# Attention gate on eight cores: seventeen weight additions moved behind the first own pair's scores, and that pair's direct contexts two steps behind their scores

## Chip, cores and metric

The kernel runs on the 8 cores of one Trainium2 chip, all with the same program. Each core takes one half of the output tokens of one of the four images and is given that image's tokens turned so that its own half comes first. The metric is the device time of the slowest core in microseconds.

## The reference, cut to what matters

Each image has 256 channels and 64 x 64 = 4096 tokens. Channels are normalised for each token, all pairs of tokens are scored, and the softmax of the scores weights the tokens. The context is averaged over tokens for a small gate (two layers), which scales the context that is added to the input.

```python
B, C, H, W = x.shape                      # 4, 256, 64, 64
x_norm = (x - mu) * jax.lax.rsqrt(var + EPS)
x_flat = x_norm.reshape(B, C, H * W)
correlation = jnp.einsum('bcn,bcm->bnm', x_flat, x_flat)
attn = jax.nn.softmax(correlation, axis=-1)
context = jnp.einsum('bcm,bnm->bcn', x_flat, attn).reshape(B, C, H, W)
s = jnp.mean(context + x, axis=(2, 3))
h = jax.nn.relu(s @ w1.T + b1)
cw = jax.nn.sigmoid(h @ w2.T + b2)
out = x + gamma * (context * cw[:, :, None, None])
```

## The kernel before

The tokens are cut into 8 blocks of 512, of which blocks 0 to 3 are the core's own, and into 32 rows of 128. A tile is the 128 x 512 scores of one row against one block. `tile_order` writes down 168 score tiles by hand, and every engine walks through that list, one step `k` a tile:

- Steps 0 to 127 ("other"): the 16 rows that are not the core's own against all 8 blocks, two rows at a time, so 16 tiles make a group (`PER_GROUP`). Tiles of the own blocks also go into the context. For every one of these tiles ScalarE makes the exponents by row into a ring, `store`, of 18 slots, and VectorE later adds them, scaled, into `weight` (`add_weight`, L919). The addition of tile k-17 (`W_LAG` is 17) is made in step k; the last of the 128 therefore fall in steps 128 to 144. `row_sums(7)` (L904, L906), which gives the scales of the last group, falls in step 128.
- Steps 128 to 151 (`PAIR0` on): six pairs of own blocks, four tiles each. The scores of a pair serve twice. As a *direct* tile they go through the same path as any: VectorE subtracts the shift (`sub`, L862), ScalarE makes the exponents in float16 and float32 (L715, L720), VectorE takes the low part (L870), and TensorE multiplies with the tokens (`context`, L1154). As a *flip* they are needed transposed: ScalarE makes a second set of exponents into `fold_src` and `fold_f32`, which lie in `keep` (`fold_exps`, L703 and L706), VectorE takes their low part (`fold_low_part`, L882), and SyncE sends each tile through a DMA transpose into `fold_dst` (L503). TensorE's `folded_context` (L1171) of a pair waits for all four transposes of the pair. The low parts of tile k are taken in step k+1.
- Steps 152 to 167: the own blocks against themselves, then the sums, the gate and the output.

Both the scores and the context of a tile are six matmuls over 512 columns (two halves of the channels by three products of high and low parts). GpSimd sends the exponents of each tile that goes into a context to an adding DMA into `zsum` (L581). TensorE, which works strictly in its program's order, has four banks for scores. A context of an "other" tile stands `LAG` = 4 steps behind its scores. The contexts of pair p stand at steps 132+4p and 133+4p (direct, two a step) and 134+4p and 135+4p (flips, two a step). `add_context` (L899) on VectorE takes up a finished accumulation one step later.

VectorE's order within a step is: `sub` of tile k, low part and fold low part of tile k-1, `add_context`, `add_weight`, `row_sums`, `low_weight`. Once all weight additions are through, `weight` is split in two float16 halves (`high_weight` on ScalarE, L725, `low_weight` on VectorE, L979), one block a step from `CAST0` = 144 on, for `weight_columns` on TensorE (L1214) in step 153.

Of the kernel before, what the change touches and what calls it, by code (L numbers as in the profile page):

```python
# [18 lines left out]
TPB = BLK // P  # L19
RING = 4  # L20
EXPONENTS = 2
LAG = 4
# [96 lines left out]
def attention_gate_kernel(nc, xt, xq, gamma, w1t, b1, w2t, b2, out):  # L119
# [16 lines left out]
    others = [tile for tile in tiles if tile.o is not None]  # L136
    keeping = {tile.k: n for n, tile in enumerate(tile for tile in tiles if tile.kept)}
    OTHERS = len(others)
    PER_GROUP = GROUP * NB
    GROUPS = OTHERS // PER_GROUP  # L140
    OWN0 = TILES - QB * TPB
    OWN_ACC0 = len(accs) - QB
    PAIR0 = others[-1].k + 1
    PAIRS = len(pairs)
    FOLDS = PAIRS * TPB
    CAST0 = PAIR0 + PER_GROUP
    turns = [[p for p in range(PAIRS) if pairs[p][0] == i] for i in range(QB)]
    assert FOLDS == OWN0 - PAIR0
    ZF = sum(1 for own in turns if own)
# [1 line left out]
    BY_ACT = 3  # L151
    EXP_SLOTS = PER_GROUP + 2
    W_LAG = PER_GROUP + 1


    Z_LATE = 3
# [10 lines left out]
    at_step = {}  # L167
    for tile in by_v:
        if tile.pair is None:
            at_step.setdefault(tile.k + LAG, []).append(tile)  # L170
        else:
            at_step.setdefault(PAIR0 + (tile.pair + 1) * TPB + tile.t // 2, []).append(tile)
    for tile in flips:
# [7 lines left out]
    with ExitStack() as ctx:  # L181
# [210 lines left out]
        def prepares(tile):  # L392

            if tile.o is None or tile.o >= PER_GROUP or tile.t:
                return 0
            i = tile.o // GROUP + BY_ACT
            return i if i < NB else 0
# [48 lines left out]
        def cols(blk):  # L446
            return slice(blk * BLK, (blk + 1) * BLK)
# [156 lines left out]
        def _(act):  # L604
# [22 lines left out]
            def row_of_x():  # L627
                act.wait_ge(xs_ps, 1)
                nc.scalar.copy(x_row[:], ps[0:1, SUM_BANK, :].rearrange("p (t c) -> p t c", t=CH)).then_inc(xrow_done, 1)
# [92 lines left out]
            def high_weight(j):  # L722

                act.wait_ge(w_done, OTHERS)
                nc.scalar.copy(wh[:, cols(j)], weight[:, cols(j)]).then_inc(wh_cast, 1)  # L725

            for tile in tiles:
# [6 lines left out]
                if tile.kind == "other":  # L734
# [4 lines left out]
                    if tile.o == PER_GROUP // 2 - 1:  # L739
                        row_of_x()  # L740
                if 0 <= tile.k - CAST0 < NB:
                    high_weight(tile.k - CAST0)
                if tile.k == OWN0 + 2:
# [14 lines left out]
        def _(dve):  # L758
# [96 lines left out]
            def sub(tile):  # L855

                dve.wait_ge(s_ready, tile.k + 1)
                if tile.o is not None and tile.o < PER_GROUP and tile.t == 0:
                    dve.wait_ge(*((shift_across[tile.blk - 1], 16) if tile.blk else (shift_done, 1)))
                if tile.v >= EXPONENTS:  # L860
                    dve.wait_ge(e_done, tile.v - EXPONENTS + 1)
                nc.vector.scalar_tensor_tensor(t_ring[:, tile.v % EXPONENTS, :], ps[:, tile.bank, :], float(2.0 ** (-2 * XS)),  # L862
                                               shift[:, cols(tile.blk)], ALU.mult, ALU.subtract).then_inc(sub_done, 1)

            def low_part(v):

                dve.wait_ge(e_done, v + 1)
                if v >= RING:
                    dve.wait_ge(*used(v - RING))
                nc.vector.tensor_tensor(el_ring[:, v % RING, :], exponents(v), eh_ring[:, v % RING, :],  # L870
                                        ALU.subtract).then_inc(el_done, 1)

            def fold_biases():

                dve.wait_ge(wide_done, QB)
                nc.vector.tensor_scalar(fold_bias, s_wide[:, :, :, 0], -1.0, None, ALU.mult).then_inc(fold_ready, 1)

            def fold_low_part(tile):

                n = folded(tile)  # L880
                dve.wait_ge(fold_exp, n + 1)
                nc.vector.tensor_tensor(fold_src[:, tile.t, 1, :], fold_f32[:, n % 2, :], fold_src[:, tile.t, 0, :],  # L882
                                        ALU.subtract).then_inc(fold_low, 1)
# [17 lines left out]
            def row_sums(g):  # L901

                dve.wait_ge(row_exp, (g + 1) * PER_GROUP)
                nc.vector.tensor_reduce(z_row[:, g % 2, :], z_part[:, g % 2], AX.X, ALU.add).then_inc(zrow_done, 1)  # L904
                dve.wait_ge(zrow_done, g + 1)
                nc.vector.reciprocal(rz_row[:, g % 2, :], z_row[:, g % 2, :]).then_inc(rzrow_done, 1)  # L906
                dve.wait_ge(rzrow_done, g + 1)

            def add_weight(tile):

                g = tile.o // PER_GROUP
                to = weight[:, cols(tile.blk)]
                frm = store[:, tile.o % EXP_SLOTS, :]
                if tile.o:
                    dve.wait_ge(w_done, tile.o)
                if g == 0 and tile.t == 0:
                    nc.vector.tensor_scalar(to, frm, rz_row[:, 0, 0:1], None, ALU.mult).then_inc(w_done, 1)
                else:
                    nc.vector.scalar_tensor_tensor(to, frm, rz_row[:, g % 2, tile.t:tile.t + 1], to, ALU.mult, ALU.add  # L919
                                                   ).then_inc(w_done, 1)  # L920

            def whole_sums(i):

                for s in range(Z_COPIES):
                    dve.wait_ge(*added(newest[i, s]))
                nc.vector.tensor_tensor(zsum[:, 0, cols(i)], zsum[:, 0, cols(i)], zsum[:, 1, cols(i)], ALU.add
                                        ).then_inc(zt_done, 1)
# [56 lines left out]
            for k in range(TILES + LAG + 2):  # L984
                tile = tiles[k] if k < TILES else None
                if tile is not None and tile.v is not None:
                    sub(tile)
                after = k - LAG - OWN0
                if after >= TPB - 1 and after % TPB == TPB - 1 and after // TPB < QB - 1:
                    whole_sums(after // TPB)  # L990
                if after == QB * TPB - 5:
                    whole_sums(QB - 1)
                if waiting is not None:
                    low_part(waiting.v)
                    if waiting.pair is not None:
                        fold_low_part(waiting)
                waiting = tile if tile is not None and tile.v is not None else None
                for done in at_step.get(k - 1, ()):
                    if done.last and done is not by_v[-1]:
                        add_context(done)  # L1000
                if k == PER_GROUP // 2:
                    fold_biases()
                if 0 <= k - OWN0 < ZF:
                    fold_sums(k - OWN0)
                if tile is not None and prepares(tile):
                    normalise(prepares(tile))
                w = tile.o if tile is not None and tile.o is not None else k - PAIR0 + OTHERS
                if 0 <= w - W_LAG < OTHERS:
                    add_weight(others[w - W_LAG])
                if w % PER_GROUP == 0 and 1 <= w // PER_GROUP <= GROUPS:  # L1010
                    row_sums(w // PER_GROUP - 1)
                if 0 <= k - 1 - CAST0 < NB:
                    low_weight(k - 1 - CAST0)
                if k == OWN0 + 3:
                    dve.wait_ge(wh_done, 1)
                    nc.vector.tensor_tensor(w_pair[:, :, 1], ps[:, SIDE, W_COL:W_COL + NT], w_pair[:, :, 0], ALU.subtract
                                            ).then_inc(wp_done, 1)
                if k == OWN0 + TPB + CH:

                    dve.wait_ge(o_ps, 1)  # L1020
                    nc.vector.tensor_reduce(osum[:], ps[:, SIDE, 0:2 * CH].rearrange("p (k a) -> p k a", k=CH),
                                            AX.X, ALU.add).then_inc(gchain, 1)
                    dve.wait_ge(row_in, 16 * CH)
                    nc.vector.tensor_reduce(xsum[:], x_part[:], AX.X, ALU.add).then_inc(xsum_done, 1)
                    dve.wait_ge(gchain, 1)
                    dve.wait_ge(xsum_done, 1)
                    nc.vector.scalar_tensor_tensor(base[:], osum[:], float(2.0 ** -XS), xsum[:], ALU.mult, ALU.add
                                                   ).then_inc(gchain, 1)
                if after >= TPB and after % TPB == 0 and after // TPB <= QB - 1:
                    own_sums(after // TPB - 1)  # L1030
                if after == QB * TPB - 3:
                    own_sums(QB - 1)
                if after > TPB and after % TPB == 2 and after // TPB <= QB - 1:
                    normalise_context(after // TPB - 1)
# [309 lines left out]
```

## Time and profile before

| what | value |
|---|---|
| median of 3 runs (lowest, highest) | 424.35 us (423.59, 424.58) |
| the profiled execution's own time | 424.6 us |
| its span on the slowest core, core 0 | 422.8 us |
| spans of the eight cores | 419.6 to 422.8 us |
| mean granted TensorE clock, core 0 (all cores) | 0.979 (0.976 to 0.983) |
| TensorE busy on core 0 | 389.6 us, 92% |
| cores whose granted clock fell to 0.5 between 276 and 284 us | 1, 4, 6, 7 |
| VectorE busy | 345.3 us, 82% |
| ScalarE busy | 275.5 us, 65% |

Busy time overlaps between engines; the idle time of an engine costs only where nothing else sets the end. The profiled execution takes 1.8 us more than its span, which is what lies around the first and the last instruction. All times of the trace below are microseconds from the start of core 0's span unless another core is named.

### The profile page before, as it was taken

The page shows a single profiled execution, that of the slowest core. Times are in us where ns is not written, and L with a number is a line of the kernel's source. Part 1 is how long each engine was busy: PE and PEld are TensorE (multiplying, and loading weights), DVE is VectorE, ACT ScalarE, POOL GpSimd, SP SyncE. Part 2 cuts the span into 40 slices and gives each one's busy share as a digit, 9 for nine tenths or more (in the row PEclk, how much of TensorE's full clock was granted, in tenths as well). Part 3 has the DMA queues.
Part 4 walks back from the last instruction along what each step waited for, and adds up shares of the span by engine and source line. Part 5 has one row for each costly group of instructions (what it writes and reads, how often), then busy time and mean ns, then how long its engine had stood idle before and what let it go on. Part 6 is the DMA issues. An engine that isn't in the chain of part 4 may idle for free.

```text
span 422.8 us, 6715 instructions; the slowest of 8 cores (419.6 to 422.8 us)
## 1 busy us (share of the span) xinstructions
PE 389.6 (92%) x2114; PEld 188.8 (45%) x2114; DVE 345.3 (82%) x602; ACT 275.5 (65%) x619; POOL 115.6 (27%) x155
## 2 busy tenths in 40 slices
PE   4776999999999999999999999869999999999980
PEld 0132345445445455455454545334444445565550
DVE  3979576788989889999999999977887885548895
ACT  1767486877887786877877776866567674345500
POOL 3786331222213122313132222322122122132100
PEclk9997999999999999999999999999999999999995
DMA  7857322442534444444453535798997976955306
GB/s 221 228 87 140 74 52 50 71 79 51 94 58 76 75 76 74 75 77 77 74 90 62 99 56 94 136 146 145 134 148 130 138 143 119 238 102 91 61 0 199
DMA packets 59462, 43.71 MB, mean 103 GB/s; under 512 B 44897, under 2 KB 44961, under 8 KB 59426
## 3 DMA queue, kind: packets, MB, share of 16 engines
q0 software_dynamic: 13392, 24.39, 35.0%
q1 hardware_dynamic: 46034, 18.89, 21.1%
q8 instruction: 17, 0.28, 0.3%
q14 instruction: 19, 0.16, 0.1%
HBM read 6.43 MB, written 2.10 MB: 20 GB/s over the span
## 4 chain that ended last, share of the span: by engine, by line
PE 63%; DVE 15%; issue 8%; ACT 4%; DMA 4%; POOL 2%; SPq 2%; DVEq 0%; ACTq 0%; POOLq 0%
PE ps L1129 30%; PE ps L1154 21%; PE ps L1171 7%; DVE cacc L899 4%; DVE weight L919 3%; ACT e_ring L720 2%; DVE t_ring L862 2%; DMA store<-xt 2%; PE ps L1135 1%; DVE el_ring L870 1%; DMA keep<-keep 1%; DVE store L1058 1%; POOL xTl L569 1%; DMA xl<-xTl 1%; PE ps L1189 1%
## 5 line engine op out<-in xcount | busy, mean ns | idle before, releaser
L581 POOL DMA_DIRECT2D zsum<-e_ring x93 | 81.2, 873 | 257.2 <-ACT e_ring L720 243.4
L862 DVE SCALAR_TENSOR_TENSOR t_ring<-ps,shift 128x512 f32<-128x512 f32 x104 | 71.5, 688 | 52.3 <-PE ps L1129 42.6
L1129 PE MATMUL ps<-xh 128*128 128x512 f16 (+3 forms) x288 | 105.2, 366 | 5.3 <-DMA xl<-xTl 3.8
L674 ACT ACTIVATE store<-ps,nbias 128x512 f32<-128x512 f32 x128 | 86.4, 677 | 31.5 <-DVE weight L919 29.0
L1129 PE MATMUL ps<-xh,xl 128*128 128x512 f16 (+3 forms) x288 | 105.2, 366 | 0.0
L1129 PE MATMUL ps<-xl,xh 128*128 128x512 f16 (+3 forms) x288 | 105.2, 366 | 0.0
L715 ACT ACTIVATE eh_ring<-t_ring 128x512 f16<-128x512 f32 x104 | 65.3, 628 | 58.7 <-DVE t_ring L862 43.7
L919 DVE SCALAR_TENSOR_TENSOR weight<-store,rz_row,weight 128x512 f32<-128x512 f32 x120 | 89.5, 746 | 0.8
L1154 PE MATMUL ps<-eh_ring,xTh 128*128 128x512 f16 x208 | 79.3, 381 | 1.3 <-DVE el_ring L870 1.3
L1154 PE MATMUL ps<-el_ring,xTh 128*128 128x512 f16 x208 | 79.3, 381 | 0.0
L1154 PE MATMUL ps<-eh_ring,xTl 128*128 128x512 f16 x208 | 79.3, 381 | 0.0
L870 DVE TENSOR_TENSOR el_ring<-e_ring,eh_ring 128x512 f16<-128x512 f32 x96 | 65.8, 686 | 6.2 <-ACT e_ring L720 6.2
L720 ACT ACTIVATE e_ring<-t_ring 128x512 f32<-128x512 f32 x96 | 59.0, 614 | 0.0
L899 DVE TENSOR_TENSOR cacc<-cacc,ps 128x1024 f32<-128x1024 f32 x43 | 52.2, 1214 | 0.0
L1129 PEld LDWEIGHTS ps<-xh 128*128 128x128 f16 x288 | 28.4, 99 | 37.1 <-ACT store L674 6.7
L1129 PEld LDWEIGHTS ps<-xh,xl 128*128 128x128 f16 x288 | 28.3, 98 | 30.4 <-issue 0.6
L1129 PEld LDWEIGHTS ps<-xl,xh 128*128 128x128 f16 x288 | 28.2, 98 | 28.3 <-issue 0.3
L1171 PE MATMUL ps<-keep,xTh 128*128 128x512 f16 x96 | 30.5, 379 | 3.1 <-DMA keep<-keep 3.1
L1154 PEld LDWEIGHTS ps<-eh_ring,xTh 128*128 128x128 f16 x208 | 20.5, 99 | 25.3 <-DVE el_ring L870 2.3
L1154 PEld LDWEIGHTS ps<-el_ring,xTh 128*128 128x128 f16 x208 | 20.4, 98 | 24.9 <-issue 0.6
L1154 PEld LDWEIGHTS ps<-eh_ring,xTl 128*128 128x128 f16 x208 | 20.4, 98 | 23.1 <-issue 0.6
L674 ACT ACTIVATION_READ_ACCUMULATOR store<-ps,nbias 128x1 f32 x128 | 24.8, 193 | 0.0
(118 smaller groups left out, 344.2 us busy)
## 6 DMA issues: line engine op xcount, KB each, us to landing
zsum<-e_ring POOLq DMA_DIRECT2D x93, 256.0 KB, 3.3
store<-xt SPq DMA_DIRECT2D x8, 512.0 KB, 9.6
store<-xq SPq DMA_DIRECT2D x4, 512.0 KB, 9.0
out<-store SPq DMA_DIRECT2D x8, 256.0 KB, 3.5
keep<-keep SPq DMA_TRANSPOSE x24, 3.8
xh<-xTh SPq DMA_TRANSPOSE x8, 3.2
xl<-xTl SPq DMA_TRANSPOSE x6, 3.1
w1T<-w1t SPq DMA_DIRECT2D x1, 64.0 KB, 11.4
```

Of the source, the lines that this page charges most:

```text
L569: nc.gpsimd.tensor_tensor(xTl[:, n:n + TPB, :], xTn[:, i % TURN_SLOTS], xTh[:, n:n + TPB, :], ALU.subtract).then_inc(xTl_done, TPB)
L581: nc.gpsimd.dma_start(zsum[:, z_copy[v], cols(tile.blk)], e_ring[:, v % E_SLOTS, :], accum_op=ALU.add).then_inc(z_added[v % E_SLOTS], 16)
L674: nc.scalar.activation(store[:, tile.o % EXP_SLOTS, :], ps[:, tile.bank, :], ACT.Exp, bias=nbias[:, n:n + 1], scale=float(2.0 ** (-2 * XS) ...
L715: nc.scalar.activation(eh_ring[:, v % RING, :], t_ring[:, v % EXPONENTS, :], ACT.Exp).then_inc(eh_done, 1)
L720: nc.scalar.activation(exponents(v), t_ring[:, v % EXPONENTS, :], ACT.Exp).then_inc(e_done, 1)
L862: nc.vector.scalar_tensor_tensor(t_ring[:, tile.v % EXPONENTS, :], ps[:, tile.bank, :], float(2.0 ** (-2 * XS)), shift[:, cols(tile.blk)], ...
L870: nc.vector.tensor_tensor(el_ring[:, v % RING, :], exponents(v), eh_ring[:, v % RING, :], ALU.subtract).then_inc(el_done, 1)
L899: nc.vector.tensor_tensor(to, to, ps[:, bank:bank + CH, :], ALU.add).then_inc(acc_done, 1)
L919: nc.vector.scalar_tensor_tensor(to, frm, rz_row[:, g % 2, tile.t:tile.t + 1], to, ALU.mult, ALU.add).then_inc(w_done, 1)
L1129: last = nc.tensor.matmul(wide(ps[:, slot, new:]), a[:, tile.row, k, :], channels(c, k, tile.blk * TPB + len(kept), TPB - len(kept)), star ...
L1154: last = nc.tensor.matmul(ps[:, bank + k, :], a[:, tile.row, k * P:(k + 1) * P], c[:, tile.v % RING, :], start=(tile.first and a is xTh an ...
L1171: last = nc.tensor.matmul(wide(ps[:, bank + k, :]), a[:, tile.row, k * P:(k + 1) * P], c, start=(tile.first and a is xTh and c is high), s ...
```

## The change

Steps 0 to 127 stay as they are. The seventeen weight additions that remained are not made one a step from step 128 on. `row_sums(7)` moves to step 132, and there the additions begin, two a step, until the last in step 140. `CAST0` becomes 128 + 4 + 8 + 1 = 141, three steps earlier. The contexts of the first pair's direct tiles go from steps 132, 132, 133, 133 to two steps behind their scores: 130, 131, 132, 133. The flips of the first pair and all the other pairs keep their steps.

```diff
-    CAST0 = PAIR0 + PER_GROUP
...
+    CAST0 = PAIR0 + TPB + W_LAG // 2 + 1
+    REST0 = OTHERS - W_LAG
...
     for tile in by_v:
         if tile.pair is None:
             at_step.setdefault(tile.k + LAG, []).append(tile)
+        elif tile.pair == 0:
+            at_step.setdefault(tile.k + LAG // 2, []).append(tile)
         else:
             at_step.setdefault(PAIR0 + (tile.pair + 1) * TPB + tile.t // 2, []).append(tile)
...
-                w = tile.o if tile is not None and tile.o is not None else k - PAIR0 + OTHERS
-                if 0 <= w - W_LAG < OTHERS:
+                w = tile.o if tile is not None and tile.o is not None else None
+                if w is not None and w >= W_LAG:
                     add_weight(others[w - W_LAG])
-                if w % PER_GROUP == 0 and 1 <= w // PER_GROUP <= GROUPS:
+                if w is not None and w and w % PER_GROUP == 0:
                     row_sums(w // PER_GROUP - 1)
+                if k == PAIR0 + TPB:
+                    row_sums(GROUPS - 1)
+                n = REST0 + 2 * (k - PAIR0 - TPB)
+                if REST0 <= n < OTHERS:
+                    for rest in others[n:n + 2]:
+                        add_weight(rest)
```

## Rows read from the trace of the kernel before

**Rows 1.** The profile's page: busy time of each engine.

```profile
PE 389.6 (92%) x2114; PEld 188.8 (45%) x2114; DVE 345.3 (82%) x602; ACT 275.5 (65%) x619; POOL 115.6 (27%) x155
```

**Rows 2.** Chain that ended last: start, us, engine, tile, line.

```profile
263.08 0.70 DVE t_ring L862
...
269.30 1.21 DVE cacc L899
274.76 0.70 DVE keep L882
275.53 5.02 DMA keep<-keep
280.80 2.75 PE ps L1171 x12
```

**Rows 3.** Windows, core 0: us, busy of each engine, PEclk, DMA share, GB/s.

```profile
268.00:270.00 2.00, 2.00 (x11) 0.88 (x9) 2.00 (x4) 2.00 (x6) 0.70 (x1) 1.00 1.04 186
...
281.00:353.00 72.00, 72.00 (x335) 32.69 (x334) 55.30 (x82) 45.49 (x96) 15.68 (x18) 1.00 0.88 138
```

**Rows 4.** Timeline, TensorE: start, us, operation, idle before and its releaser.

```profile
265.50 0.38 PE L1129 MATMUL ps<-xh 128*128 128x512 f16 x1
...
274.90 0.39 PE L1154 MATMUL ps<-eh_ring,xTh 128*128 128x512 f16 x1 [1.00 <-DVE el_ring L870]
277.29 0.38 PE L1129 MATMUL ps<-xh,xl 128*128 128x512 f16 x1
```

**Rows 5.** Timeline, VectorE, steps 128 to 132.

```profile
263.69 0.74 DVE L919 SCALAR_TENSOR_TENSOR weight<-store,rz_row,weight 128x512 f32<-128x512 f32 x1
...
264.74 0.69 DVE L862 SCALAR_TENSOR_TENSOR t_ring<-ps,shift 128x512 f32<-128x512 f32 x1
265.35 0.68 DVE L870 TENSOR_TENSOR el_ring<-e_ring,eh_ring 128x512 f16<-128x512 f32 x1
266.23 0.69 DVE L882 TENSOR_TENSOR keep<-keep 128x512 f16<-128x512 f32 x1 [0.20 <-ACT keep L706]
...
270.43 0.74 DVE L919 SCALAR_TENSOR_TENSOR weight<-store,rz_row,weight 128x512 f32<-128x512 f32 x1
271.10 0.68 DVE L862 SCALAR_TENSOR_TENSOR t_ring<-ps,shift 128x512 f32<-128x512 f32 x1
```

**Rows 6.** Timeline, ScalarE: exponents of tiles 128 to 131.

```profile
263.80 0.63 ACT L715 ACTIVATE eh_ring<-t_ring 128x512 f16<-128x512 f32 x1 [0.55 <-DVE t_ring L862]
...
266.09 0.62 ACT L715 ACTIVATE eh_ring<-t_ring 128x512 f16<-128x512 f32 x1
...
268.36 0.64 ACT L715 ACTIVATE eh_ring<-t_ring 128x512 f16<-128x512 f32 x1
...
271.81 0.63 ACT L715 ACTIVATE eh_ring<-t_ring 128x512 f16<-128x512 f32 x1 [1.05 <-DVE t_ring L862]
```

**Rows 7.** First fold transpose, core 0: ns of issue, its start, us to landing.

```profile
L503 SPq DMA_TRANSPOSE keep<-keep x1: 1287/1287/1287, 267.0 to 267.0; - x1
DMA to landing us min/median/max: 3.4/3.4/3.4
```

**Rows 8.** First and fourth fold transpose, core 5.

```profile
L503 SPq DMA_TRANSPOSE keep<-keep x1: 1305/1305/1305, 264.9 to 264.9; - x1
DMA to landing us min/median/max: 3.5/3.5/3.5
...
L503 SPq DMA_TRANSPOSE keep<-keep x1: 1407/1407/1407, 273.4 to 273.4; - x1
DMA to landing us min/median/max: 4.3/4.3/4.3
```

**Rows 9.** Core 4, a window after its flips begin; flips of cores 4 and 0.

```profile
278.00:280.00 2.00, 2.00 (x6) 0.73 (x5) 1.60 (x2) 1.03 (x3) 0.42 (x1) 0.50 1.24 166
...
L1171 PE MATMUL ps<-keep,xTh x96: 379/379/631, 277.7 to 363.7; 128*128 128x512 f16 x96
...
L1171 PE MATMUL ps<-keep,xTh x96: 377/379/379, 280.8 to 365.1; 128*128 128x512 f16 x96
```

## The prediction

> **What bounds the kernel now.** I read the page first. TensorE is busy for 92% of the span, VectorE for 82% [rows 1]. That is an average, so I went to the chain of waits to see who bounds which stretch. The reader is to see in it that VectorE sets the time up to the fold low part of tile 131, at 274.76, that one DMA follows, the fourth transpose of the first pair, and that TensorE then takes the flips up at 280.80 [rows 2]. From 281 to 353 the windows show TensorE busy for 72.00 of 72.00 us [rows 3]. So nothing that only relieves VectorE or ScalarE after 280.8 can shorten the run, and whatever brings 280.80 forward shortens it by the same amount, as long as the dense stretch stays dense. TensorE's timeline has the other side: its last scores before the flips start the last of their matmuls at 277.29 [rows 4], the flips their first at 280.80 [rows 2]. A matmul follows the last by 0.216 ((2.75 - 0.38)/11 in the chain's row of twelve [rows 2]), so the array is free from 277.51 and stands for about 3.3 us. It has a second gap, of 1.00 us before the context of tile 131, which waited for that tile's low part [rows 4].
>
> **Part 1, VectorE in steps 128 to 131.** Removed there are four weight additions and the row sums. An addition goes from its start at 270.43 to the next one's start at 271.10, so 0.67; the first addition and the sums together take 263.69 to 264.74, so 1.05 [rows 5]. Sum ahead of the fold low part of tile 131: 1.05 + 3 x 0.67 = 3.06 us. Not all of that can arrive, because ScalarE also sets the pace: exponents of tiles 128, 129, 130 start at 263.80, 266.09, 268.36, 2.28 us apart without idle time, and those of tile 131 waited 1.05 for VectorE [rows 6]. I walk through it with the pitches of the rows: `sub` 0.61 (264.74 to 265.35), low part and fold low part the same, 0.60, addition to the context 1.13 (269.30 to 270.43) [rows 2, 5]; the exponents start 0.72 after the start of `sub` (263.08, 263.80), and the fold low part can start 2.43 after them (263.80, 266.23, released by ScalarE) [rows 2, 5, 6].
> Step 128: `sub` 263.08 as before. Step 129: `sub` 263.69, fold low part of 128 still at 266.23, bound by ScalarE. Step 130: `sub` 266.83, low 267.43, fold low part of 129 at 266.09 + 2.43 = 268.52, addition to the context 269.12 to 270.25. Step 131: `sub` 270.25, low 270.86, fold low part of 130 at 271.46. Step 132: `sub` 272.06; exponents of tile 131 at 270.25 + 0.72 = 270.97; fold low part of 131 at 270.97 + 2.43 = 273.40, against 274.76. So 1.36 of the 3.06 us arrive at the fourth transpose, which would be issued at 274.17.
>
> **Part 2, the transposes.** Whether these 1.36 us reach TensorE depends on the DMA. The first transpose landed 3.4 us after its issue at 267.01, at 270.4, the fourth 5.02 us after its issue at 275.53, at 280.55 [rows 2, 7]. The four thus landed (280.55 - 270.4)/3 = 3.4 us apart, though they were issued only (275.53 - 267.01)/3 = 2.8 us apart. On core 5 it is (273.4 + 4.3 - 268.4)/3 = 3.1 [rows 8]. The DMA share was already 1.04 in 268 to 270 [rows 3]; the adding DMAs of the same tiles share the engines. This looks like a queue with a backlog, and what stands in it is the same after the change. Bounds: with a free queue and 5.02 to landing the flips start 1.36 earlier; with a saturated one that serves a tile each 3.4 us they start as before, gain 0. A denser stream could not make them later except by the share that the adding DMA of tile 132 takes, whose exponents start at 270.97 + 2.28 = 273.25 instead of 273.56 + 0.72 = 274.28, so about 1 us earlier too; half of that, 0.3, is my bound on the bad side. By the rows I take a service of 3.25, between cores 0 and 5: 270.4 + 3 x 3.25 = 280.15, a gain of 0.40.
> The windows show the share at 1.04 while both kinds are in flight [rows 3]. The Trainium skill (DMA: Bandwidth & Descriptors, Queues, rings and completion order) says that each DMA engine goes round-robin between the queues that have work, packet by packet; by that rule alone the transposes get half of the engines however early they are issued, and the gain would be 0, against 1.36 by the landing time of one row alone.
>
> **Part 3, contexts of tiles 128 to 131.** They are 24 matmuls at 0.216, 5.2 us of TensorE work that stays, moved to steps 130 to 133. It now queues ahead of the scores of 131, 132 and 133. The context of 128 waits for the low part, which VectorE starts at about 264.98 (265.35 before [rows 5]) and ends 0.68 later; TensorE is through with the scores of 130 at 265.50 (the next ones start there [rows 4]), so it waits 0.2 us. Scores of 131 are then through at 268.3, two microseconds ahead of `sub` at 270.25; scores of 132 at 270.9 for a `sub` at 272.06. TensorE waits 0.7 us for the low part of tile 130 (270.86 + 0.68) and is through with the scores of 134 at about 276.8, instead of 277.5. It then stands until the transposes have landed, at 280.15 + 0.25 (280.55 to 280.80 [rows 2]) = 280.40. So the early contexts are worth nothing by themselves here: TensorE waits 3.6 us instead of 3.3. They would cost if the low part of 130 were 2 us late, which would make it the context, not the transpose, that sets `sub` of 132. No queue but TensorE's is passed; no DMA moves with them.
>
> **Part 4, VectorE in steps 132 to 140.** Added are nine steps with two additions (one in the last) and the sums. Step 132 ends at 273.40 + 0.60 + 0.39 (the sums, 1.05 less one addition) + 1.34 = 275.73, still before the 274.76 + 0.60 + 0.67 = 276.03 of the kernel before. Step 133 takes 3 x 0.60 + 1.34 = 3.14 and step 134 1.13 more, which ends at 283.1; `sub` of 135 can only follow the scores of 135 (flips 2.6 and scores 1.3 after 280.40, 284.3), so both are hidden. Afterwards a step of TensorE is 18 matmuls, 3.89. VectorE needs per two steps 6 x 0.60 + 4 x 0.67 + 1.13 = 7.4 us of 7.8: hidden, with 0.2 a step to spare; in single steps `sub` may be 0.4 late, covered by the three steps between a tile's scores and its context or the next use of its bank. The fold low parts stand ahead of the additions in their step, so the transposes of the second pair go out at the same distance from TensorE's steps as before. Cost 0.
>
> **Part 5, the casts three steps earlier.** Eight conversions on ScalarE and eight on VectorE move from steps 144 to 152 to 141 to 149, all under the dense stretch, in which VectorE is busy for 55.3 and ScalarE for 45.5 of 72 us [rows 3]. The loads of the output's x follow the last transposes on SyncE in any case. 0.
>
> **Sum.** 0 (TensorE) + 0.40 (transposes) + 0 + 0 = 0.4 us less on core 0. The profiled execution takes 424.6 with its 1.8 around the span of 422.8, 0.25 above the median of 424.35; the difference of the sum carries over: 424.2 for that execution, **423.95 for the median**.
>
> **Rivals.**
> A, *the queue is free*: the fourth transpose takes its 5 us wherever it is issued, and the whole 1.36 arrives: 423.0. For it: the latencies rise and fall (3.4, then 5.0), core 5's fourth took 4.3 [rows 7, 8]. Against it: landings 3.4 apart.
> B, *nothing arrives*: service of 3.4 a tile, 424.35. The rows of core 0 say so, those of core 5 speak against it.
> C, *the clock*, on the other side. On core 4 TensorE's granted clock was 0.50, which is 1.2 GHz, right after the wait for the transposes [rows 9], and its flips took from 277.7 to 363.7, 86.0 us, against 84.3 on core 0 where the clock stayed at 2.4 GHz [rows 9]. The price is 1.7 us. If my wait of 3.6 instead of 3.3 us makes core 0, the slowest, fall as well, the time is 424.35 - 0.4 + 1.7 = 425.65. It decides only if the fall comes on a core within 1.3 us of the slowest one. The wait without work before it is shorter on the other hand (1.0 us before tile 131 is gone), and four of the eight cores (0, 2, 3, 5) kept their clock through the same wait, core 0 among them.
> The clock fell to 0.50 after the wait on core 4 [rows 9]. The Trainium skill (TensorE: Matmul & The Clock Gate, HAM oscillation — how this bites in real kernels) says that a wait for DMA between bursts of matmuls can let the clock fall, so that the next burst starts cold. By that rule core 0 too could lose the 1.7; the trace agrees for core 4 and not for core 0.
> D, *VectorE becomes the bound* in steps 132 to 140: it needs 7.4 of 7.8 us. If its pieces came 10% longer, 8.1, four and a half pairs of steps would lose 0.3 each, 1.5 in all: 425.05. No row shows such lengthening.
>
> **Chances.** The forecast (gain 0.2 to 0.85) 0.35, A 0.32, B 0.16, C 0.13, D 0.04. The likeliest, taken alone, gives 423.5 to 424.2. The range goes from 422.7, which holds A, to 425.2, which leaves out most of C and the edge of A. One measurement of this kernel tells 0.2%, 0.85 us, from no change. Faster by more: A and a tail of the forecast, 0.36. Within: most of the forecast and B, 0.48. Slower: C and D, 0.16.
>
> **What would show it.** In the profile after: fold low part of tile 131 near 273.4 of a core whose `sub` of 128 is at 263.1; the fourth transpose issued near 274.2 with 6 us to landing instead of 5; contexts of 128 to 131 between the scores; the wait before the flips near 3.5 us as the only one; TensorE dense for the following 72 us; the row of clocks as before. A landing in 5 us proves A, 6.4 us B, a 0.5 clock after 280 on the slowest core C, and idle TensorE between 284 and 315, waiting for VectorE, D. The prediction is wrong if the DMA engines are not what the transposes wait for.

## The result, and the profile after

The changed kernel takes 427.6 us (median of 5 runs, 427.11 to 429.01) against 424.58 for the kernel before (median of 5, 423.59 to 425.19): ratio 1.0078, 95% interval 1.0061 to 1.0095. It is 3 us slower. The profiled execution's slowest core spans 425.6 us (before 422.8), the eight cores 423.0 to 425.6 (before 419.6 to 422.8).

The chain of waits of the changed kernel, core 0 (the line numbers are nine higher on TensorE and three on the other engines, for the lines added):

```profile
261.53 0.69 DVE t_ring L865
263.88 0.77 ACT keep L709 x2
267.57 1.22 DVE cacc L902
271.84 0.70 DVE keep L885
272.62 9.04 DMA keep<-keep
281.91 4.74 PE ps L1180 x12
286.65 1.29 PE ps L1138 x6
```

To be compared with [rows 2]: the fold low part of tile 131 now starts 271.84 - 261.53 = 10.31 us after the subtraction of tile 128, where it was 274.76 - 263.08 = 11.68. That is the forecast to 0.01 (10.32). The transpose behind it takes 9.04 us instead of 5.02, so the flips start 20.38 us after that subtraction instead of 17.72. And the first twelve matmuls of the flips then take 4.74 us instead of 2.75. TensorE's timeline shows how long it stood before them:

```profile
281.91 0.58 PE L1180 MATMUL ps<-keep,xTh 128*128 128x512 f16 x1 [6.51 <-DMA keep<-keep]
```

VectorE's timeline shows the walk of Part 1 at its end: no addition between the pieces, and the second subtraction follows the first fold low part at once:

```profile
268.70 0.68 DVE L865 SCALAR_TENSOR_TENSOR t_ring<-ps,shift 128x512 f32<-128x512 f32 x1
269.30 0.68 DVE L873 TENSOR_TENSOR el_ring<-e_ring,eh_ring 128x512 f16<-128x512 f32 x1
269.90 0.69 DVE L885 TENSOR_TENSOR keep<-keep 128x512 f16<-128x512 f32 x1
270.50 0.68 DVE L865 SCALAR_TENSOR_TENSOR t_ring<-ps,shift 128x512 f32<-128x512 f32 x1
```

The windows of the same stretch (us, busy PE, PEld, DVE, ACT, POOL, granted TensorE clock, DMA share, GB/s):

```profile
274.00:276.00 2.00, 1.39 (x7) 0.43 (x5) 2.00 (x4) 1.07 (x4) 0.34 (x1) 1.00 1.16 186
276.00:278.00 2.00, 0.00 (x0) 0.00 (x0) 1.96 (x4) 1.42 (x4) 0.88 (x1) 1.00 1.50 104
278.00:280.00 2.00, 0.00 (x0) 0.00 (x0) 2.00 (x4) 1.73 (x4) 0.00 (x0) 0.79 1.45 99
282.00:284.00 2.00, 2.00 (x6) 0.61 (x6) 0.02 (x1) 0.00 (x0) 0.87 (x1) 0.50 1.19 236
```

Here is what to see. The DMA share is the sum of the packets' times over the time of the core's 16 engines; it can pass 1. Between 276 and 280 it is 1.50 and 1.45, and the engines move about 100 GB/s, where [rows 3] have 186 at a share of 1.04. Packets take longer and less arrives. That is not only another mix of the two kinds. These are packets, MB and share for each kind (q1 are the transposes, q0 the adding DMAs), in 268 to 270 of the kernel before and then in 276 to 280 of the changed one:

```profile
q1 hardware_dynamic: 1056, 0.26, 68.2%
q0 software_dynamic: 70, 0.11, 35.3%
```

```profile
q1 hardware_dynamic: 911, 0.23, 93.4%
q0 software_dynamic: 91, 0.17, 54.0%
```

The share times 16 engines times the window, over the packets, makes 21 ns for a packet of a transpose and 161 ns for one of an adding DMA in the first, 66 and 380 ns in the second: both kinds slowed. Meanwhile TensorE stands still, its granted clock falls in 278 to 280, and it is at 0.50, which is 1.2 GHz, when the flips begin.

The third transpose already took 7.8 us (ns of issue, its start, us to landing):

```profile
L506 SPq DMA_TRANSPOSE keep<-keep x1: 1723/1723/1723, 270.7 to 270.7; - x1
DMA to landing us min/median/max: 7.8/7.8/7.8
```

The kernel before has such a transpose too, the fifth, whose place in the trace I had read as off the path and left out of the argument:

```profile
L503 SPq DMA_TRANSPOSE keep<-keep x1: 2883/2883/2883, 278.0 to 278.0; - x1
DMA to landing us min/median/max: 8.8/8.8/8.8
```

And it has the same fall of the rate, only later, from 280 on, when TensorE no longer waits for the first pair (window of the kernel before, core 0):

```profile
280.00:286.00 6.00, 5.20 (x25) 2.40 (x26) 3.29 (x5) 1.99 (x5) 0.87 (x1) 1.00 1.34 117
```

Once the flips have begun, TensorE is dense again (the window after them):

```profile
286.00:353.00 67.00, 67.00 (x312) 30.38 (x311) 53.58 (x78) 44.47 (x92) 14.32 (x17) 1.00 0.76 126
```

**The balance on core 0.** From the subtraction of tile 128 to the flips +2.66 us (17.72 to 20.38). From the flips' start to the weight columns' matmuls (280.80 to 357.15 before, 281.91 to 360.25 after) +1.99, the clock (4.74 for the first twelve flips instead of 2.75). The subtraction itself came 1.55 earlier in this execution, which is the scatter of the load phase (medians over the cores differ by 0.1). Sum 2.66 + 1.99 - 1.55 = 3.10; the chain's last stretch on VectorE starts at 417.88 instead of 414.78, which is 3.10.

### The profile page after: what moved, and what is told of

It reads as the page before. It is cut to its first block, busy times and chain, and to the rows that moved or that the text cites. A ratio compares the mean times of both kernels' runs of the same rounds, so it can differ in the third digit from the quotient of the medians.

```text
span 425.6 us, 6716 instructions; the slowest of 8 cores (423.0 to 425.6 us)
## 1 busy us (share of the span) xinstructions
PE 391.3 (92%) x2114; PEld 189.3 (44%) x2114; DVE 347.3 (82%) x602; ACT 275.5 (65%) x619; POOL 115.1 (27%) x155
## 4 chain that ended last, share of the span: by engine, by line
PE 61%; DVE 17%; issue 9%; ACT 6%; DMA 4%; POOL 2%; DVEq 0%; ACTq 0%; SPq 0%; POOLq 0%
PE ps L1138 29%; PE ps L1163 20%; PE ps L1180 8%; DVE cacc L902 4%; ACT e_ring L723 2%; DVE t_ring L865 2%; DVE weight L922 2%; DMA keep<-keep 2%; DVE keep L786 2%; PE ps L1144 1%; DMA store<-xt 1%; ACT eh_ring L718 1%; DVE store L1067 1%; POOL xTl L572 1%; DVE el_ring L873 1%
## 5 line engine op out<-in xcount | busy, mean ns | idle before, releaser
L1180 PE MATMUL ps<-keep,xTh 128*128 128x512 f16 x96 | 32.0, 396 | 6.5 <-DMA keep<-keep 6.5
## 6 DMA issues: line engine op xcount, KB each, us to landing
w1T<-w1t SPq DMA_DIRECT2D x1, 64.0 KB, 10.9
```

The costliest lines, as they stand in the source:

```text
L1180: last = nc.tensor.matmul(wide(ps[:, bank + k, :]), a[:, tile.row, k * P:(k + 1) * P], c, start=(tile.first and a is xTh and c is high), s ...
```

## The experiments

All times below are read in one way: us after the start of tile 128's first fold exponents on ScalarE (L703 in the kernel before), as a median over the eight cores of a profiled execution, good to about 0.1. "To land" is from the issue of a transpose to its landing; then follows the time from the first to the last flip's start, and in brackets on how many cores the granted clock fell to 0.5 between 270 and 295 us, around the first pair's flips.

| kernel | 3rd, 4th transpose issued | 3rd, 4th, 5th: us to land | flips start | first to last flip (cores whose clock fell) | median us | ratio to before (95%) |
|---|---|---|---|---|---|---|
| before | 8.2, 10.7 | 3.9, 4.7, 8.5 | 15.6 | 85.0 (4) | 424.58 | |
| changed | 7.4, 9.3 | 5.5, 8.8, 7.5 | 18.4 | 86.5 (8) | 427.60 | 1.0078 (1.0061 to 1.0095) |
| weights_only | 7.4, 9.3 | 5.4, 7.8, 7.7 | 17.5 | 87.1 (8) | 427.51 | 1.0068 (1.0042 to 1.0094) |
| contexts_only | 8.2, 10.7 | 4.0, 4.6, 7.9 | 15.6 | 84.3 (1) | 425.24 | 1.0011 (0.9997 to 1.0025) |
| one_in_flight | 10.3, 15.4 | 5.0, 3.4, 6.5 | 19.0 | 86.6 (8) | 430.20 | 1.0119 (1.0073 to 1.0166) |
| no_pair0_sums | 7.4, 9.3 | 3.1, 3.7, 5.1 | 13.3 | 84.3 (1) | 420.97 | 0.9906 (0.9884 to 0.9928) |
| sums_later | 7.4, 9.3 | 3.1, 3.1, 4.5 | 12.6 | 86.8 (0) | 424.57 | 1.0008 (0.9984 to 1.0032) |
| sums_later_weights_before | 8.2, 10.6 | 3.1, 3.1, 3.7 | 14.0 | 87.6 (1) | 425.93 | 1.0042 (1.0025 to 1.0059) |
| one_at_130 | 8.0, 10.0 | 4.0, 5.0, 6.2 | 15.2 | 85.2 (4) | 423.65 | 0.9984 (0.9968 to 1.0001) |
| filled_wait | 7.4, 9.3 | 5.3, 9.4, 8.5 | 19.1 | 84.3 (0) | 426.99 | 1.0062 (1.0034 to 1.0089) |
| before_flips_136 | 8.2, 10.7 | 4.0, 4.7, 8.6 | 15.6 | 81.8 (0) | 421.48 | 0.9932 (0.9910 to 0.9954) |
| after_flips_136 | 7.4, 9.3 | 6.2, 8.9, 7.9 | 18.6 | 83.4 (7) | 424.82 | 1.0002 (0.9981 to 1.0023) |
| one_at_130_flips_136 | 8.0, 10.0 | 4.2, 5.0, 6.3 | 15.2 | 82.5 (0) | 421.07 | 0.9922 (0.9903 to 0.9940) |
| one_at_130_flips_135 | 8.0, 10.0 | 4.2, 5.1, 6.2 | 15.4 | 83.0 (0) | 421.16 | 0.9915 (0.9898 to 0.9931) |
| transposes_held | 8.6, 10.9 | 4.8, 5.7, 7.2 | 16.8 | 86.2 (8) | 428.04 | 1.0048 (1.0028 to 1.0068) |
| sums_held | 7.4, 9.3 | 4.7, 5.8, 8.1 | 15.5 | 85.9 (5) | 426.44 | 1.0013 (0.9991 to 1.0034) |

The kernel before took 424.5 to 424.7 beside the first twelve and 425.66 beside the last two, so kernels are compared by their ratios. Without a fall and without a further wait the first to last flip take 84.3. In the two "sums_later" kernels what is above that starts with a wait in front of the second pair's flips (below); in sums_later_weights_before the clock fell behind that wait, on core 7 at 293.5, and just outside the window, at 295.8 and 296.4, on cores 3 and 0. In the "flips" kernels the flips stand later in the program, so 84.3 becomes 81.7 (136) or 83.0 (135).

### Which part of the change

```diff
# weights_only, on the changed kernel
-        elif tile.pair == 0:
-            at_step.setdefault(tile.k + LAG // 2, []).append(tile)
# contexts_only, on the kernel before
+        elif tile.pair == 0:
+            at_step.setdefault(tile.k + LAG // 2, []).append(tile)
```

> One part of the change alone: the weight additions are held back, the first pair's contexts keep their old steps. Theory Q (the held-back additions let VectorE issue the four transposes within 7.2 us instead of 8.5, and transposes and adding DMAs together pile up in the DMA engines, which then serve them more slowly): the fourth transpose takes 8 to 9 us to landing as in the changed kernel, the flips start about 20.4 us after the start of tile 128's subtraction, the clock falls, and the time is 427 to 428. Theory C (the early contexts do the harm: TensorE's work is used up before the wait, which is longer and colder): this kernel behaves like the one before, flips 17.7 us after that subtraction or earlier, 424 to 424.6.

> The other part alone: the first pair's direct contexts two steps behind their scores, weight additions one a step as before. Theory Q: the fourth transpose keeps its 5 us, the flips start at 17.7 us after the start of tile 128's subtraction as in the kernel before, 424.0 to 424.8. Theory C: 426.5 to 428.

Both went as theory Q has it and against theory C. The held-back additions alone make the loss (1.0068 of 1.0078), the early contexts alone nothing that this measurement tells. The sizes are a little off: the fourth transpose of weights_only takes 7.8 us where 8 to 9 was expected, and contexts_only, at 425.24, is above the 424.8 of Q but far from the 426.5 of C. The chain of weights_only on its slowest core, 4, and of contexts_only on its slowest, 3:

```profile
272.13 0.70 DVE keep L883
272.91 8.66 DMA keep<-keep
281.82 5.28 PE ps L1178 x12
```

```profile
274.97 0.70 DVE keep L884
275.75 4.72 DMA keep<-keep
280.71 2.75 PE ps L1173 x12
```

The same transpose, 4.72 us where the additions stand between the tiles and 8.66 where they don't.

### What the transposes wait for

```diff
# one_in_flight, on the changed kernel, SyncE
                     wait_apart(sp, (fold_low, p * TPB + t + 1))
+                    if p == 0 and t:
+                        wait_apart(sp, (fold_across[t - 1], 16))
# no_pair0_sums, on the changed kernel
-        if tile.v >= len(by_v) - Z_LATE:
+        if tile.v >= len(by_v) - Z_LATE or tile.pair == 0:
             continue
```

> The changed kernel, and in the first pair SyncE issues a transpose only once the one before it has landed. Theory S (what slows the engines is a second transpose queued behind the first): each takes 3.4 to 3.8 us, the fourth lands some 14 us after the first was issued (16.2 in the changed kernel, 13.5 before), the flips start 1.5 to 2 us earlier than in the changed kernel, 425 to 426. Theory Q in its simple form (the sum of all bytes in the engines counts, in whatever order they were issued): still 16 us or later, 427.5 or more.

> The changed kernel without the adding DMAs of the first pair's four direct tiles; this leaves those tiles' exponents out of the column sums, so the output is not the reference's. Both Q and S, if the adding DMAs are what the transposes share the engines with: each transpose lands in 3.0 to 3.4 us, the fourth about 10.5 us after the first was issued, flips some 6 us earlier than in the changed kernel, no fall of the clock, 419.5 to 421.5. If the transposes hinder each other alone: the fourth still takes 6 us or more, 424 or more.

one_in_flight refutes theory S as it was put, 3.4 to 3.8 us each and a gain: with never two transposes of the pair in flight the second and third still take 4.6 and 5.0 us (the third 6.6 on cores 0, 4 and 6), one behind the other, and the fourth lands later than in the changed kernel (18.8 against 18.1). It does not clear the transposes: none took the 8.8 us, the fourth only 3.4, so the run leaves it open whether a second transpose in flight has a part in the slowest landings. no_pair0_sums shows that the adding DMAs have one. Without those of four tiles the same early transposes take 3.0 to 3.7 us. On core 2 (fourth transpose, then all flips' first and last start, 84.3 us apart):

```profile
L506 SPq DMA_TRANSPOSE keep<-keep x1: 1232/1232/1232, 273.7 to 273.7; - x1
DMA to landing us min/median/max: 3.7/3.7/3.7
...
L1180 PE MATMUL ps<-keep,xTh x96: 376/379/379, 277.7 to 362.0; 128*128 128x512 f16 x96
```

This kernel leaves out work, so its 421 us only bounds what the contention costs: 5.1 us of flips' start (18.4 to 13.3).

### Moving the adding DMAs

```diff
# sums_later on the changed kernel, sums_later_weights_before on the kernel before; GpSimd
-                if tile.v in sent:
+                if tile.v in sent and tile.pair != 0:
                     add_sums(tile)
+                if tile.pair == 0 and tile.t == TPB - 1 and tile.v is not None and tile.kind == "direct":
+                    wait_apart(pool, (fold_across[TPB - 1], 16))
+                    for held in by_v:
+                        if held.pair == 0:
+                            add_sums(held)
```

> The changed kernel, and GpSimd issues the adding DMAs of the first pair's four direct tiles only when the fourth transpose has landed. If transposes and adding DMAs in the engines together are what makes the fourth transpose take 9 us: each transpose lands in 3.0 to 3.2, the flips start about 14.2 us after the start of tile 128's subtraction instead of 20.4, and if the adding DMAs that come later in a bunch hit nothing that TensorE waits for: 420.5 to 421.5. If the pile-up is only moved, to the second pair's transposes: 423 to 426.

> The kernel before with the same later adding DMAs, the additions as before. With the DMA engines free the transposes land 3.1 us after their issue; the fourth is issued 1.36 us later than in the changed kernel with that edit, so this one takes 1.2 to 1.5 us more than that one, 421.8 to 423: the change would then be worth what VectorE's walk says, where the engines are free. If the change is harmful for any other reason, this one is the faster of the two.

The transposes land in 3.0 to 3.1 and the flips start at 12.6, 5.8 us earlier than in the changed kernel, but the time only comes down to that of the kernel before. The bunch of adding DMAs meets the second pair's transposes. TensorE's timeline on core 1, its waits in front of the first and of the second pair's flips:

```profile
274.99 0.38 PE L1185 MATMUL ps<-keep,xTh 128*128 128x512 f16 x1 [0.56 <-DMA keep<-keep]
...
293.03 0.38 PE L1185 MATMUL ps<-keep,xTh 128*128 128x512 f16 x1 [2.34 <-DMA keep<-keep]
```

That is the "only moved" outcome, in the middle of its range. The pair of kernels answers another question: with the engines free the flips start 14.0 - 12.6 = 1.4 us earlier when the additions are held back, as VectorE's walk had it (1.36). The times differ by as much (425.93 - 424.57 = 1.36, ratios 1.0042 and 1.0008), but this is weaker evidence: the two intervals overlap, both kernels missed the times expected with free engines, and the first to last flip take 0.7 us longer in the slower one, with a fall of the clock behind the second pair's wait on three cores. So the change does on VectorE and for the flips' start what it was made for, where the transposes are not held up; that the time follows is likely and not shown.

### How near is too near

```diff
# one_at_130, on the changed kernel, VectorE
+                if k == PAIR0 + 2:
+                    add_weight(others[REST0])
-                n = REST0 + 2 * (k - PAIR0 - TPB)
-                if REST0 <= n < OTHERS:
+                n = REST0 + 1 + 2 * (k - PAIR0 - TPB)
+                if REST0 < n < OTHERS:
```

> The changed kernel with one of the seventeen additions made in step 130: the third transpose is issued as late as in the kernel before, the fourth 0.7 us earlier than there and 0.7 later than in the changed kernel. If the slowing starts as soon as the third transpose is issued while the second is in the engines: it does not start before the fourth here, the fourth takes 5 to 6 us, flips at 17.0 to 18.0 us after the start of tile 128's subtraction, 424 to 425. If it grows evenly with how close they are: 7 us, flips at 19, 426.

A single addition put back into VectorE's walk, 0.66 us, is enough: third and fourth transpose are issued 0.6 to 0.7 later than in the changed kernel, the fourth lands in 5.0 instead of 8.8 and so 3.1 us earlier in all (15.0 against 18.1). Between these two kernels the step is abrupt: an even growth would have made 7 us. Nearness alone is not the rule either, since the fifth transpose of the kernel before, 2.5 us behind the fourth as that is behind the third, took 8.5. The time is 0.16% under the kernel before, which the interval doesn't tell from no change.

```diff
# transposes_held, on the changed kernel, SyncE
+                    if p == 0 and t >= 2:
+                        wait_apart(sp, (fold_exp, t + 2))
# sums_held, on the changed kernel, GpSimd
+                if tile.pair is not None and 3 <= tile.k - PAIR0 <= 4:
+                    wait_apart(pool, (fold_exp, tile.k - PAIR0 + 1))
                 if tile.v in sent:
```

> The changed kernel; SyncE holds the third and the fourth transpose of the first pair until ScalarE has the second set of exponents of tiles 131 and 132, so they are issued about 8.6 and 10.8 us after the first fold exponents instead of 7.4 and 9.3, as in the kernel before (8.2, 10.6). The adding DMAs keep their early times. If it is the crowding of the transposes that makes the engines lose throughput: the fourth takes 4.5 to 5.3 us, flips at 15.6 to 16.3, 424 to 425.3. If it is the adding DMAs of tiles 131 and 132 that come too early: the fourth still takes 7 us or more, 427 to 428.

> The changed kernel; GpSimd holds the adding DMAs of tiles 131 and 132 by the same two conditions, 8.6 and 10.8 instead of 7.9 and 10.1 us after the first fold exponents; the transposes keep their early times. If the crowding of the transposes counts: the fourth still takes 7.5 to 9 us, 427 to 428. If the adding DMAs count: 5 us, flips at 14.5 to 15.5, 423.5 to 424.5.

Neither stream alone is at fault; holding back the transposes by 1.2 and 1.6 us or the two adding DMAs by 1.3 us takes the fourth transpose from 8.8 to 5.7 or 5.8. With the adding DMAs held the transposes keep their early issue and the fourth lands at 15.2, as early as in the kernel before (15.4), from the same work that took until 18.1. Its landing time on core 0:

```profile
L506 SPq DMA_TRANSPOSE keep<-keep x1: 1431/1431/1431, 274.6 to 274.6; - x1
DMA to landing us min/median/max: 5.4/5.4/5.4
```

The expected times came only in part: sums_held is level with the kernel before, not faster, with the clock fallen on five cores, and transposes_held stays 0.5% slower, because the fourth is issued late and the clock falls on all eight.

### The price of the clock

```diff
# filled_wait, on the changed kernel, TensorE, before the first pair's flips
+                    if tile.pair == 0:
+                        pe.wait_ge(acc_done, tile.acc - 1)
+                        for _ in range(28):
+                            nc.tensor.matmul(wide(ps[:, bank, :]), xTh[:, 0, 0:P], channels(xh, 0, 0, TPB),
+                                             start=True, stop=True)
```

> The changed kernel with 28 more matmuls of 512 columns, 6.05 us, on TensorE in front of the first pair's flips; they go into the bank that the flips overwrite. If the fall of the clock costs what the first twelve flips took longer (4.74 instead of 2.59): the clock stays up, the flips start where they did, and the time is 425.3 to 425.9, 2 us less than the changed kernel. If the clock costs nothing: 427.6.

The clock stayed up on all cores, and first to last flip took 84.3 us instead of 86.5, so the fall costs 2.2 us in the changed kernel's flips. Windows of core 7 (us, busy PE, clock, DMA share, GB/s):

```profile
270.00:276.00 6.00, 5.50 (x26) 1.00 1.14 161
276.00:282.00 6.00, 6.00 (x30) 1.00 1.39 177
```

But only 0.6 us of it reached the time, 426.99 where 425.3 to 425.9 was expected, and the intervals of the two kernels (1.0034 to 1.0089 and 1.0061 to 1.0095) overlap: the fourth transpose took 9.4 instead of 8.8 and the flips started 0.7 later. These two would leave 1.5 us. Whether the added matmuls slow the DMA, or this is scatter (8.3 to 10.5 between the cores), stays open.

### Scores in front of the wait

```diff
# ..._flips_136: on the kernel before, the changed kernel and one_at_130
     for tile in flips:
+        if tile.pair == 0:
+            at_step.setdefault(PAIR0 + TPB + TPB, []).append(tile)
+            continue
...
+    for k in at_step:
+        at_step[k].sort(key=lambda c: c.cx)
# one_at_130_flips_135: the step is PAIR0 + TPB + TPB // 2 + 1 + tile.t // 2
```

> The kernel before with the first pair's four flips all in step 136, ahead of the second pair's direct contexts: the scores of tiles 135 and 136, 2.6 us of TensorE work, go in front of the wait for the fourth transpose. If only the wait in front of the flips counts: it shrinks from 3.3 to 0.7 us, 422.0 to 422.8. If the DMA engines set the pace of this stretch (theory Q): the transposes of tiles 134 and 135 are issued earlier into engines that are behind, become slow themselves, and the second pair's flips wait: 423.5 to 425.

> The changed kernel with the same later flips. Its wait of 4.5 to 6.5 us shrinks by 2.6, or the DMA engines pile up further. If the wait is all: 425 and no fall of the clock on most cores, so 423.5 to 425; if theory Q holds: 426 to 428.

> The kernel with one addition made in step 130, with the same later flips. If the wait is all: the landing of the fourth transpose is earlier than TensorE's arrival, no wait, 421 to 422. If theory Q holds: 423 to 424.5, with a wait in front of the second pair's flips.

> The same with the flips one step later only, two in step 135 and two in step 136: 1.3 us of scores in front of the wait. If the wait is all: 422 to 422.8; if theory Q holds: 423 to 424, no better than without it.

Here "the wait is all" was right for the kernels whose fourth transpose takes 5 us: 421.48, 421.07 and 421.16, 0.7 to 0.85% under the kernel before, and no core's clock fell there. Two of them came out below the times expected (422.0 to 422.8). These beat both kernels. The three don't differ by more than their intervals, so holding back part of the additions is worth nothing that this measurement tells beside the later flips. A shorter wait is left in places, 1.18 us in front of the second pair's flips on core 5 of before_flips_136. The changed kernel gains much the same, 2.8 us, from the edit (427.6 to 424.8) and keeps its distance, since its fourth transpose keeps its 8.9 us; the clock still fell on seven cores, where most had been expected to keep it. So the cause of the gain, the shorter wait or the clock that stays up with it, is not taken apart here. TensorE's timeline of core 3, the slowest of before_flips_136, with what is left of the wait:

```profile
281.04 0.38 PE L1176 MATMUL ps<-keep,xTh 128*128 128x512 f16 x1 [0.57 <-DMA keep<-keep]
```

## Why the prediction was wrong

**Bound of the stretch: right.** The flips wait for the fourth transpose, and TensorE was dense behind it in every kernel with the old order but the two "sums_later" ones, whose second pair's flips waited too. Outside these, what moved the flips' start moved the time, with the clock on top.

**Part 1, VectorE: right.** 1.36 us of the 3.06 removed arrive at the fourth transpose; measured 1.37, and 1.4 in the pair of kernels with the engines free.

**Part 2, the transposes: wrong, and this is the step that failed.** I took the DMA for a queue that serves the same work at the same rate, whenever it is issued ("what stands in it is the same after the change"), and bounded the loss at 0.3 us. The flips came 2.7 us later on core 0 instead of 0.4 earlier. The engines are not such a queue: with the third and fourth transposes issued 0.8 and 1.4 us earlier they fell on core 0 from 186 GB/s to about 100, at a share of 1.5 instead of 1.04, while the first pair's transposes were in them. The fourth transpose then took 8.8 us in the median. Take the adding DMAs away and it takes 3.7, put 0.66 us of VectorE work between the tiles and it takes 5.0, hold back either stream and it takes 5.7 or 5.8. The kernel before has the fall of the rate as well, from 280 on, behind the landing that TensorE waits for; the change brought it in front of that landing. What in the engines makes the rate fall stays open. The warning was in the trace of before, in the row shown above: a fifth transpose of 8.8 us, issued while the fourth was 2.5 us into its own 5. By my own model it should have landed 3.4 us after the fourth, which makes 5.9. The gain of 0 that the prediction drew from the round-robin rule of the Trainium skill (DMA: Bandwidth & Descriptors, Queues, rings and completion order) missed as well: the prediction applied it to a rate taken as constant, and the rate fell.

**Part 3, the contexts: right.** TensorE was through with the scores of 134 at 281.91 - 6.51 = 275.4 by the idle time before the flips, 13.9 after tile 128's subtraction, where I had 276.8 - 263.08 = 13.7; the early contexts alone changed nothing (1.0011).

**Parts 4 and 5: right in their cost of 0.** Two additions a step from 132 and the casts three steps earlier stayed hidden; the window from 286 to 353 is full.

**Rivals.** A and B both assumed the wrong model of the engines. C, the clock, was the right second term, but not as the rare case for which I had held it (0.13): the wait became 6.5 us on core 0 and the clock fell on all eight cores, before on four. By the Trainium skill (TensorE: Matmul & The Clock Gate, Part 1: The HAM clock gate (the "warmup" mystery)) the clock is set by how busy TensorE has been of late; filled_wait agrees, 84.3 us with the array kept busy against 86.5. D did not happen; its time was added up wrongly too, 424.35 - 0.4 + 1.5 makes 425.45 and not 425.05.

**The sizes.** Forecast -0.4; measured +3.0. On core 0: +2.66 transposes, +1.99 clock, -1.55 scatter of the start. The term that the sum had as -0.40 (transposes) measured +2.66, and the clock, which the sum left out, +1.99.

## What to carry to other kernels

When a change sends transfers off earlier into engines that are already shared between two streams, look in the trace for the slowest transfer of the same kind, also where nobody waits for it, and ask what was in flight with it: that row, not the median and not the one on the path, shows what crowding costs. Do not take it for granted that engines with a backlog serve the same work in the same total time; here they lost throughput. And where TensorE must wait for a transfer, look first for independent matmuls of its own program to put in front of the wait: here that gained 0.7 to 0.85%, and bringing the transfer's issue forward lost 0.8%.

## What the runs showed of the hardware, not expected

- DMA transposes and adding DMAs of 256 KB each: without adding DMAs beside it a transpose lands in 3.0 to 3.1 us (sums_later). Beside them, at one pair per 2.5 to 3.6 us, the first four land in 3.4 to 4.7, but the fifth in 8.5 (the kernel before). With the third and fourth issued 0.8 and 1.4 us earlier, with their adding DMAs, these land in 5.5 and 8.8. While that lasts core 0 shows a DMA share of 1.5 and 100 GB/s, and packets of both kinds take 2.4 to 3.2 times as long. Why the rate falls is not shown; that both streams have a part in it is (no_pair0_sums, transposes_held, sums_held).
- Issuing the transposes one at a time doesn't help: 4.6, 5.0 and 3.4 us for the second to fourth, in sequence, and flips at 19.0 instead of 18.4 (one_in_flight).
- The fall of TensorE's clock to 1.2 GHz before the flips made the first to last flip 1.5 to 1.7 us longer on the cores of the kernel before on which it came, and 1.4 to 2.8 on those of the changed one (84.3 without). It came on four of eight cores of the kernel before, on all eight of the changed one, and on none where matmuls filled the wait (filled_wait) or scores stood in front of a transpose that took 5 us.
